# A top-2 expert router that lists its tokens group by group, with the sums kept in the output tensor

### What is the reference?

```python
x = x + _L0_gnn_ref(_layernorm(x), L0_gnn_W, L0_gnn_a, adj)        # 4 heads, masked softmax over 8192 x 8192
x = x + _L0_ffn_ref(_layernorm(x)[None], ...)[0]

# _L0_ffn_ref: E = 8, K = 2, D = 256, H = 512
xn = (x - mu) * rsqrt(var + EPS) * gamma + beta
logits = xn @ Wr + br
top_vals, top_idx = top_k(logits, 2)
w = softmax(top_vals)
w_full = w scattered to the two chosen experts
for e in range(E):
    h = gelu(xn @ W1[e] + b1[e], approximate=False)
    y = y + (h @ W2[e] + b2[e]) * w_full[..., e, None]
```

### Which lines change?

Each expert gets a region of its own in the list tensor, large enough for 8192 tokens and one tile, so that a token's place needs only the expert's running count. `route` picks the experts after every group of two chunks (1024 tokens): VectorE chooses, TensorE sums the picks over the partitions and the tiles with bfloat16 matrices (`positions`), VectorE adds the running counts (`locate`), and GpSimd scatters the group's rows at once. The order is first choices of group g, then second choices of group g - 1. The scores come from products with the router's weights as the stationary side, which gives 8 x 512 per chunk, and are turned back by four small transposes. The gates are Sigmoids of the gap of the two scores on ScalarE, in turn with the square roots. The tail of each region is blanked at the end by eight copies from a spare tile, instead of 38 blank tiles copied during `attend` (now 6). A table gives each of the 39 tiles its expert and its place: whole tiles of all experts first, then the eight last tiles, then blank ones. `experts` reads both from the table; blank entries carry the row number 8192, and its scatters leave out rows past the bound. x1 is built in the output tensor and the results are added there; the copy at the end is gone.

```diff
-            nc.gpsimd.iota(blank[:, :, D].bitcast(U32), pattern=[[P, TILES]], base=N,
-                           channel_multiplier=1).then_inc(s_blank, 1)
+            nc.gpsimd.iota(blank[:, :, D].bitcast(U32), pattern=[[0, TILES]], base=N,
+                           channel_multiplier=0).then_inc(s_blank, 1)
...
-            sp.dma_start(slots[0:CH, :].rearrange("(t p) f -> p t f", p=P), blank[:, :, :]).then_inc(filled, 16)
+            sp.dma_start(slots[spare:spare + CH, :].rearrange("(t p) f -> p t f", p=P), blank[:, :, :]).then_inc(filled, 16)
...
-    SLOT_TILES = slots.shape[0] // CH
+    BLANKS = (slots.shape[0] - spare) // CH
...
                     sp.dma_start(x1_dram[at, :], x[at, :]).then_inc(s_copied, 16)
-                if Q % 6 == 5 and blanks < SLOT_TILES:
+                if Q % 6 == 5 and blanks < BLANKS:
                     sp.dma_start(slots_v[blanks], slots_v[0]).then_inc(filled, 16)
                     blanks += 1
...
-            sp.wait_ge(filled, 16 * SLOT_TILES)
+            sp.wait_ge(filled, 16 * BLANKS)
...
-def route(nc, x1_dram, slots, table, gamma, beta, wr, br, N):
+def route(nc, x1_dram, slots, table, gamma, beta, wr, br, N, NS):
...
     D = x1_dram.shape[1]
     NE = wr.shape[1]
     NT, NC, KD = N // P, N // CH, D // P
-    SLOT_TILES = slots.shape[0] // CH
-    STEPS_E = N // CH
+    REGION = N // CH + 1
     W = slots.shape[1]
     RING = 4
+    GROUP = 2
+    GT = GROUP * TILES
+    NG = NC // GROUP
+    SEATS = 2 * NE
...
+        psS = ctx.enter_context(nc.psum_tensor("r_psS", [NE, CH], F32))
+        psL = ctx.enter_context(nc.psum_tensor("r_psL", [P, TILES, NE], F32))
+        psW = ctx.enter_context(nc.psum_tensor("r_psW", [P, GT + 1, NE], F32))
...
+        s_sc1 = [sem("r_first_scattered0"), sem("r_first_scattered1")]
...
-            sp.dma_start(brow[:, :], br.rearrange("(u e) -> u e", u=1).broadcast_to([P, NE])).then_inc(s_small, 16)
+            sp.dma_start(bcol[:, :], br.rearrange("(e u) -> e u", u=1)).then_inc(s_small, 16)
...
-            sp.wait_ge(s_owner, 1)
-            sp.dma_start(table, owner_i[0:1, :]).then_inc(s_tab, 16)
+            sp.wait_ge(s_fill, 1)
+            for e in range(NE):
+                at = sp.value_load(fill_i[0:1, e:e + 1], min_val=0, max_val=NE * REGION * CH - CH)
+                sp.dma_start(slots[bass.ds(at, CH), :].rearrange("(a r) f -> a (r f)", a=16),
+                             blank).then_inc(s_filled, 16)
+            sp.wait_ge(s_table, 2)
+            sp.dma_start(table, table_i[0:1, :, :].rearrange("p a n -> p (a n)")).then_inc(s_tab, 16)
+            sp.wait_ge(s_filled, 16 * NE)
             sp.wait_ge(s_tab, 16)
...
-            pool.wait_ge(s_const, 9)
-            pool.wait_ge(s_nrm, NC)
-            pool.wait_ge(s_slot, 1)
-            pool.wait_ge(s_gate, 1)
-            for t in range(NT):
-                nc.gpsimd.indirect_dma_start(out=slots, out_offset=bass.IndirectOffsetOnAxis(slot[:, 0, t:t + 1], 0),
-                                             in_=rows[:, t, :], in_offset=None).then_inc(s_sc1, 16)
-            pool.wait_ge(s_slot, 2)
-            pool.wait_ge(s_gate, 2)
-            for t in range(NT):
-                nc.gpsimd.indirect_dma_start(out=slots, out_offset=bass.IndirectOffsetOnAxis(slot[:, 1, t:t + 1], 0),
-                                             in_=rows[:, t, :], in_offset=None).then_inc(s_sc2, 16)
+            pool.wait_ge(s_const, 14)
+
+            def scatter(g, k, landed):
+                for t in range(GT * g, GT * (g + 1)):
+                    nc.gpsimd.indirect_dma_start(out=slots,
+                                                 out_offset=bass.IndirectOffsetOnAxis(slot[:, k, t:t + 1], 0),
+                                                 in_=rows[:, t, :], in_offset=None).then_inc(landed, 16)
+
+            for g in range(NG):
+                pool.wait_ge(s_nrm, GROUP * (g + 1))
+                pool.wait_ge(s_slot, 2 * g + 1)
+                pool.wait_ge(s_gate1, g + 1)
+                scatter(g, 0, s_sc1[g % 2])
+                if g:
+                    pool.wait_ge(s_slot, 2 * g)
+                    pool.wait_ge(s_gate2, g)
+                    scatter(g - 1, 1, s_sc2)
+            pool.wait_ge(s_slot, 2 * NG)
+            pool.wait_ge(s_gate2, NG)
+            scatter(NG - 1, 1, s_sc2)
...
+            def scored(c):
+                k = c % 2
+                act.wait_ge(s_sps, c + 1)
+                if c == 0:
+                    act.wait_ge(s_small, 32)
+                if c >= 2:
+                    act.wait_ge(s_lgps, c - 1)
+                nc.scalar.activation(score[k][:, :], psS[:, :], ACT.Identity, bias=bcol[:, 0:1],
+                                     scale=1.0).then_inc(s_score, 1)
+
+            def read(c):
+                act.wait_ge(s_lgps, c + 1)
+                nc.scalar.activation(logits[:, TILES * c:TILES * (c + 1), :], psL[:, :, :],
+                                     ACT.Copy).then_inc(s_lg, 1)
+
+            def first_gates(g):
+                act.wait_ge(s_gap, g + 1)
+                if g == 0:
+                    act.wait_ge(s_const, 14)
+                nc.scalar.activation(rows[:, of(g), D + 1], gap[g % 3][:, :], ACT.Sigmoid).then_inc(s_gate1, 1)
+
+            def second_gates(g):
+                act.wait_ge(s_sc1[g % 2], 16 * GT * (g // 2 + 1))
+                nc.scalar.activation(rows[:, of(g), D + 1], gap[g % 3][:, :], ACT.Sigmoid,
+                                     scale=-1.0).then_inc(s_gate2, 1)
+
             act.wait_ge(s_const, 1)
-            for c in range(NC):
-                root(c)
-                if c >= 2:
-                    turned(c - 2)
-            turned(NC - 2)
-            turned(NC - 1)
-            act.wait_ge(s_gap, 1)
-            nc.scalar.activation(gap[:, :], gap[:, :], ACT.Exp).then_inc(s_exp, 1)
+            for i in range(NC + 2):
+                if i < NC:
+                    root(i)
+                if i >= 2:
+                    turned(i - 2)
+                    scored(i - 2)
+                if i >= 3:
+                    read(i - 3)
+                if i >= 2 * GROUP + 1 and i % GROUP == 1:
+                    first_gates((i - 2 * GROUP - 1) // GROUP)
+                if i >= 3 * GROUP + 1 and i % GROUP == 1:
+                    second_gates((i - 3 * GROUP - 1) // GROUP)
+            read(NC - 1)
+            first_gates(NG - 1)
+            for g in range(NG - 2, NG):
+                second_gates(g)
...
+            steps = 0
+
+            def done(instruction):
+                nonlocal steps
+                steps += 1
+                instruction.then_inc(s_v, 1)
+                dve.wait_ge(s_v, steps)
+
+            three = [P, GT, NE]
+
+            def per_expert(row):
+                return row.unsqueeze(1).broadcast_to(three)
+
+            def per_token(col):
+                return col.unsqueeze(2).broadcast_to(three)
+
+            def pick(scores, k, chosen):
+
+                done(nc.vector.tensor_reduce(best[:, k, :], scores, AX, ALU.max))
+                done(tt(tmp[:, :, :], scores, per_token(best[:, k, :]), ALU.is_equal))
+                done(tt(tmp[:, :, :], tmp[:, :, :], per_expert(rev[:, :]), ALU.mult))
+                done(nc.vector.tensor_reduce(rank[:, k, :], tmp[:, :, :], AX, ALU.max))
+                done(tt(chosen, per_token(rank[:, k, :]), per_expert(rev[:, :]), ALU.is_equal))
+
+            def choose(g):
+
+                one, two = first[g % 2][:, :, :], second[g % 2][:, :, :]
+                given = logits[:, of(g), :]
+                dve.wait_ge(s_lg, GROUP * (g + 1))
+                if g == 0:
+                    dve.wait_ge(s_const, 14)
+                pick(given, 0, one)
+                done(stt(out=rest[:, :, :], in0=one, scalar=-BIG, in1=given, op0=ALU.mult, op1=ALU.add))
+                pick(rest[:, :, :], 1, two)
+                if g >= 2:
+                    dve.wait_ge(s_pos, g - 1)
+                tt(both[g % 2][:, :, :], one, two, ALU.add).then_inc(s_both, 1)
+                if g >= 3:
+                    dve.wait_ge(s_gate2, g - 2)
+                tt(gap[g % 3][:, :], best[:, 0, :], best[:, 1, :], ALU.subtract).then_inc(s_gap, 1)
+
+            def locate(g):
+
+                run = start0[:, :] if g == 0 else place[(g - 1) % 2][:, GT, :]
+                at = place[g % 2]
+                dve.wait_ge(s_pos, g + 1)
+                tt(at[:, :, :], psW[:, :, :], run.unsqueeze(1).broadcast_to([P, GT + 1, NE]),
+                   ALU.add).then_inc(s_placed, 1)
+                dve.wait_ge(s_placed, g + 1)
+                for k, chosen in enumerate((first, second)):
+                    done(tt(rest[:, :, :], chosen[g % 2][:, :, :], at[:, 0:GT, :], ALU.mult))
+                    done(nc.vector.tensor_reduce(slot_f[:, k, :], rest[:, :, :], AX, ALU.add))
+                    nc.vector.tensor_copy(slot[:, k, of(g)], slot_f[:, k, :]).then_inc(s_slot, 1)
+                    dve.wait_ge(s_slot, 2 * g + k + 1)
```

(180 more changed lines are left out.)

77 lines of the change are left out of this document (24 added, 53 removed).

### What did one profiled run look like?

How to read it: one execution, slowest core, us unless ns; L and a number is a source line. 1 busy time by engine, 2 the same in 40 slices (tenths; PEclk the granted TensorE clock), 3 DMA queues, 4 the chain that set the end, 5 groups by cost and what they waited for, 6 DMA issues and landing times. The chain is left out here.

```text
span 3003.6 us, 101174 instructions
## 1 busy us (share of the span) xinstructions
PE 2622.3 (87%) x44986; PEld 2517.4 (84%) x44986; DVE 2475.8 (82%) x3068; ACT 2396.8 (80%) x3874; POOL 567.6 (19%) x453
## 2 busy tenths in 40 slices
PE   7779999999999999999999999999873009999994
PEld 3679999999999999999999999999873008889993
DVE  6988999999999999999999999999862007777773
ACT  6499999999999999999999999999720006666662
POOL 0000000000000000000000000000003764666663
PEclk9989999999999999999999999999955559999997
DMA  6868667686676866767677776642131237888886
GB/s 146 105 121 146 90 97 87 96 109 81 96 87 95 102 87 97 87 94 111 80 97 87 97 107 81 96 59 41 22 118 40 101 107 170 187 183 182 183 184 169
DMA packets 417239, 324.80 MB, mean 108 GB/s; under 512 B 303485, under 2 KB 377093, under 8 KB 407749
## 3 DMA queue, kind: packets, MB, share of 16 engines
q1 hardware_dynamic: 373604, 205.47, 31.8%
q0 software_dynamic: 43200, 112.88, 31.7%
HBM read 406.08 MB, written 150.37 MB: 185 GB/s over the span
## 5 line engine op out<-in xcount | busy, mean ns | idle before, releaser
L687 ACT ACTIVATE g_step<-src,dsharp 128x512 fp8e4<-128x512 f32 x3072 | 1894.5, 713 | 14.0 <-PE g_acc L844 12.5
L844 PE MATMUL g_acc<-V,g_B 128*128 128x130 f16 (+1 forms) x20480 | 1010.6, 210 | 61.2 <-DVE g_B L751 35.6
L844 PEld LDWEIGHTS g_acc<-V,g_B 128*128 128x128 fp8e4 x20480 | 975.8, 97 | 70.3 <-issue 69.6
L844 PE MATMUL g_acc<-V,g_step 128*128 128x130 f16 (+1 forms) x20480 | 1003.5, 209 | 24.8 <-issue 24.7
L844 PEld LDWEIGHTS g_acc<-V,g_step 128*128 128x128 fp8e4 x20480 | 969.3, 97 | 27.6 <-issue 27.3
L751 DVE TENSOR_TENSOR g_B<-g_step,g_A 128x2048 uint32<-128x2048 uint32 x256 | 584.5, 2283 | 16.1 <-ACT g_A L698 7.0
L757 DVE TENSOR_TENSOR g_step<-g_B,g_A 128x2048 uint32<-128x2048 uint32 x256 | 584.5, 2283 | 1.1
L730 DVE TENSOR_SCALAR g_step<-src,ndst 128x512 fp8e4<-128x512 f32 x1024 | 427.3, 479 | 34.4 <-PE g_acc L844 33.3
L59 POOL DMA_DIRECT2D adj_scratch<-in_adj x128 | 116.7, 912 | 1741.2 <-DVE g_B L751 1671.1
L1289 POOL DMA_INDIRECT x_scratch<-e_y,e_rows x156 | 302.7, 1940 | 200.9 <-ACT e_y L1325 158.4
L741 DVE TENSOR_SCALAR g_A<-raw 128x2048 fp8e4<-128x2048 fp8e5 x224 | 272.7, 1217 | 0.0
(11 more groups left out here) (167 smaller groups left out, 2157.6 us busy)
## 6 DMA issues: line engine op xcount, KB each, us to landing
adj_scratch<-in_adj POOLq DMA_DIRECT2D x128, 512.0 KB, 8.7
e_rows<-slot_scratch SPq DMA_DIRECT2D x39, 516.0 KB, 5.4
e_w1raw<-in_L_ffn_W SPq DMA_DIRECT2D x39, 512.0 KB, 5.7
e_w2raw<-in_L_ffn_W SPq DMA_DIRECT2D x39, 512.0 KB, 4.6
slot_scratch<-slot_scratch SPq DMA_DIRECT2D x38, 516.0 KB, 9.5
src<-src_scratch SPq DMA_DIRECT2D x16, 1024.0 KB, 11.6
p_xin<-in_x SPq DMA_DIRECT2D x16, 512.0 KB, 3.4
x_scratch<-g_sums POOLq DMA_DIRECT2D x16, 512.0 KB, 11.5
```

The costliest lines, as they stand in the source:

```text
L687: last = nc.scalar.activation(step[Q % SETS][:, h, jj, :], src[c % 2][:, h, :], ACT.Sigmoid, bias=dsharp[:, QT * q + jj, h:h + 1], scale=S ...
L844: last = nc.tensor.matmul(acc[:, bank, at:at + hi - lo], mask[:, h, jj, t * P:(t + 1) * P], rows[:, lo:hi], start=(q == 0 and jj == 0 and ...
```

### How fast was the old version?

| What | Value |
|---|---|
| Time, median of 3 runs | 3006.82 us |
| Profiled execution: its time, its span | 3005.29 us, 3003.6 us |
| Busy over the span: PE, DVE, ACT, POOL | 87%, 82%, 80%, 19% |
| `attend` ends, `route` starts its loads | 2182 us |
| First normalised chunk turned by PE in `route` | 2193.96 us |
| Granted clock, 2182 to 2240 and 2240 to 2268 us | 0.50, 0.50 |
| PE busy, 2240 to 2268 us | 28.00 of 28.00 us |
| PE and DVE busy, 2268 to 2400 us | 11.75 and 20.00 of 132 us |
| PE busy, 2600 to 2800 us (`experts`) | 199.64 of 200 us |
| First product and last product of `experts` | 2480.88 us, 2961.36 us: 12.3 us for each of 39 tiles |
| Scatter of `experts` (POOL, 156 of them), mean | 1.94 us |

### Did it help?

The edit saved 2.2% of the run time.

The kernel takes 2939.74 us (median of four runs, 2937.54 to 2941.23) against 3006.18 us for the kernel before on the same chip: ratio 0.978, 95% interval 0.9763 to 0.9797. The profiled executions span 3003.6 us before and 2939.5 us after.

The account below looks back on a forecast made before the run. The prediction took the kernel to be bound between 2276 and 2469 us by picks and then 128 serial GpSimd scatters, without TensorE. Gains of 51 (list) + 27 (copy) - 1 (table value) = 77 us gave 2930 us, range 2912 to 2954.

Parts of the forecast that it names:

- A chain without TensorE ahead of the scatters of the old kernel: Old kernel, 2276 to 2469 us: picks for all tokens, then 128 scatters taking 162 us, bound it without TensorE.
- First scatter at about 2240 us: Router: list scatters start once the first group is picked, about 2240 us, some 46 us after the first chunk is turned.
- Groups of 20 to 23 us, GpSimd about level with them, a few microseconds of waiting: Router: a group takes 20 to 23 us against GpSimd's 20.2 us; last scatter at 2410 us instead of 2461.
- What makes a group long: Router: chunk scores, about 3.8 us at clock 0.50, stand in a loop with ScalarE's copies, table loads and VectorE's picks.
- The copy at the end, 27 us: End of the kernel: the copy to the output goes, saving 27 us of the 28 us from 2975.6 to 3003.6.
- 1 us for the table value ahead of the first rows: Start of `experts`: the extra table value ahead of the first load of rows costs about 1 us.
- Nothing said of `experts`, so no change there: Expert stage: the forecast's sum holds no term for it beyond the 1 us ahead of the first load of rows.
- The rival, a bound that makes each scatter of results 4 us long: Scatters of results in `experts`: bound checking slows all 156, adding 190 us, giving 3120 us; slower had chance 0.04.
- list: Router's list scatters: the last is issued at 2410 us instead of 2461, a gain of 51 us.
- start of `experts`: Ahead of the first load of rows: the extra table value costs about 1 us, entered as -1 in the sum.

### Why was the prediction right, and where its steps missed?

The time was forecast at 2930 us and measured at 2939.7, from 3006.2 us. The main cause is what the forecast named: 128 list scatters, which GpSimd issues 1.265 us apart, 162 us in all, used to start when all tokens were picked and now run beside the chunks. With the scatters held back until the last group was placed, the kernel took 3047.7 us, 108 us more than the changed kernel and 40 more than the old one. So the overlap is worth 108 us, and the grouped router gives much of that back: counted from the last sums of the attention, the last places are known after 188.5 us (2364.6 - 2176.1) where it was 123.9 (2298.5 - 2174.6), 64.6 us later. The last scatter then follows the last places by 50.6 us (2415.2 - 2364.6) where it was 162.7 (2461.2 - 2298.5), 112.1 us less; 112.1 - 64.6 is the 47.5 us that the list gained. The finer router is slow by itself: with the scatters held back, the last places still took 184.4 us.

That the forecast came within 10 us is in part luck. The mechanism held, but several terms were off and some of the errors cancel.

Step by step:

- **A chain without TensorE ahead of the scatters of the old kernel.** Nearly: four counting products of TensorE, 3.9 us, stood in it, and VectorE waited 2.7 us for them. The sum does not use this.
- **First scatter at about 2240 us.** It came at 2226.7, 13 us sooner.
- **Groups of 20 to 23 us, GpSimd about level with them, a few microseconds of waiting.** Mis-sized: groups took 23.7 to 23.8 us, and GpSimd's waits ahead of the five groups that follow the first were 13.0, 3.7, 3.7, 3.7 and 3.7 us, 26 us more than its usual 0.3 us gaps. The forecast had allowed 8 us for waiting. That the last scatter, forecast at 2410, was issued at 2415.2 is luck: the start 13 us too early and the 18 us of waiting too many nearly cancel.
- **What makes a group long.** Table loads of ScalarE were named as part of the round. They are not: with the square root left out, and so without the loads, groups stayed 23.7 us apart and the kernel took 2935.6 us, 4.1 less, little more than executions scatter. TensorE's order is part of it: with a chunk's scores ahead of the next chunk's turning, groups came 21.2 to 22.1 us apart and the kernel took 2929.7 us. As the rows of waits show it, the round runs from VectorE (pick or locate, measure, normalise) to TensorE (turn, score) to ScalarE (copy) and back, each waiting for the last.
- **The copy at the end, 27 us.** 24.8 us: the last bias to the end took 41.9 us with the copy and takes 17.1 without. The forecast left 4.5 us from the last scatter's issue to the end (31.5 before, less 27); it takes 6.8 (2939.5 - 2932.7). With the sums in a scratch tensor and copied again, the end took 42.4 us.
- **1 us for the table value ahead of the first rows.** About right, and hidden: from the load of the table to the first product it became 0.8 us longer (12.3 us for 11.5), but from the last list scatter's issue to that load 2.5 us shorter (5.6 for 8.1), so that the piece as a whole became 1.7 us shorter. Why the list was complete sooner behind its last scatter is not shown.
- **Nothing said of `experts`, so no change there.** This step failed: from its first product to its last bias the stage went from 480.8 to 489.2 us. The cause is the bound on the scatters of results. With it, a tile's first scatter starts half a microsecond later behind the gates (a register move of 0.03 us appears ahead of each scatter; why the delay is as long as that is not shown), 0.6 us ahead of VectorE's cast of the turned rows instead of 1.1, the cast takes 0.96 us instead of 0.69, and TensorE waits for its result. With the sums in a scratch tensor and no bound, the rest as changed, the cast took 0.69 us and the stage 481.4; with the same scratch tensor and a bound that leaves nothing out, 0.94 and 489.0 (2963.2 us against 2956.7 for the whole kernel).
- **The rival, a bound that makes each scatter of results 4 us long.** It did not come about: they took 1.89 us on average, 1.94 before. The bound cost time in another way.

The terms by name, forecast and measured: list 51 and 47.5 us (the shift of 1.5 us in the stages ahead of it not counted), copy 27 and 24.8, start of `experts` -1 and +1.7, `experts` 0 and -8.4. Without that last term the time would have been 2931.3 us, within 2 us of the forecast; but that, too, has errors in it that cancel, 3.5 and 2.2 us one way and 2.7 the other.

On the cast and the scatter, the Trainium skill, SBUF — State Buffer, section "Who interferes with whom", says that casts can run in a mode that uses the port pair VectorE shares with GpSimd, and that whoever issues first holds the pair for its whole instruction while the other fully blocks. The trace agrees that the two delay each other, but not for the whole of a scatter's record: the scatter was the first to start in both kernels, 0.59 and 1.09 us ahead of the cast, and the cast lost 0.27 us in one case and nothing in the other, where the scatter's record of 1.63 us became 1.86. Kept out for the whole record, the cast would have waited for about 1.04 us in the first case (1.63 - 0.59); instead it ended before the scatter did (0.59 + 0.96 = 1.55 us behind its start), and the measurement decides. In four kernels (the one before, the changed one and the two with the sums in a scratch tensor), the 74 casts that were lengthened had begun 0.51 to 0.80 us behind a scatter's start, and all ended 1.55 to 1.61 us behind it. That is as if the cast could begin only 0.86 us behind the scatter's start, an estimate from these rows (1.55 - 0.69). Six casts that began 0.11 to 0.54 us behind it were not lengthened. Where the cast began 0.89 us or more behind, it kept its 0.69 us, and the scatter ended 0.08 to 0.09 us after it. So each delays the other only in a part of the scatter's time; what GpSimd does in that part is not shown by these runs.

### What carries over to other kernels?

Work that a single engine issues one by one (here 128 indirect DMAs) is worth starting as soon as its first input is known, even where producing the inputs in pieces makes the producer slower: 108 us were won by overlap (the time with all scatters held back against the time without) and 65 lost to the finer chain. Then follow one piece around: where each engine's wait ends on the next engine, only what stands in that round counts, and an order on one engine can matter more than a visible cost such as a table load. When an engine off the path gets an extra step, look whether it now meets an instruction on the path; a delay of half a microsecond in a tile on GpSimd, which is busy for only 285 us from 2440 to 2920 us, cost 8 us here.

### What was not expected of the hardware?

- A bound on an indirect DMA of GpSimd moves the first one behind a wait by 0.5 us (idle 3.98 for 3.50 us in the two runs that differ in it alone), though the register move that comes with it takes 0.03 us; the three behind it keep their gap of 0.30 us.
- VectorE's 128x1024 cast takes 0.69 us or 0.94 to 0.96, by when a scatter of GpSimd has started, and the scatter 1.86 or 1.63 us, the other way round. In a tile where the scatter began only 0.34 us ahead, they took 0.69 and 1.55.
- The clock granted to TensorE in the router averaged 0.65 from 2220 to 2300 us, and moved between two levels within a chunk. From 2265 to 2270 us, where TensorE turned and scored a chunk without a pause, it was 0.50 (1.2 GHz). From 2271 to 2274 us, where TensorE was busy for 0.38 us, it was 1.00 (2.4 GHz), and from 2275 to 2280 us, where the next chunk was turned and scored, 0.50 again. So the products of these two chunks met the lower level and the pauses behind them the higher. Chunks' scores took 2.99 to 3.58 us. In the kernel before, the clock was 0.50 from 2182 to 2268 us, with TensorE busy for all of the time from 2240.
